# Layer 0 of four batches as fp32 matmuls, and new instruction orders in the first three pairs

### What is the reference?

```python
x = x + einsum('bct,bcd->bdt', x, L0_weights[itok_B_0_15])        # layer 0: x is 32 x 128 x 2048, a 128x128 matrix per batch
base   = einsum('btd,od->bto', x, W)                               # layer 1: W is 2048 x 2048
logits = einsum('btd,ed->bte', x, Wr) + one_hot(itok_B_0_7) * 5.0
topw, topi = top_k(logits, 2)
gates  = sum(one_hot(topi) * softmax(topw)[..., None], axis=-2)
lora   = einsum('bter,bte,eor->bto', einsum('btd,erd->bter', x, A), gates, B)
x = x + base + 2.0 * lora
```

### What does the change do?

The scales of the first four batches (`PLAIN = 4`) are still found, but neither x nor the matrix is split for them. The identity is added to the matrix in place (`plain_x`), and each 128x128 tile of layer 0 is one matmul of fp32 words. As x is not scaled there, the factor at the evacuation is taken from ones. The matrices of batches 0 and 1 are loaded from SyncE's queue in place of ScalarE's, the words of A ahead of the first weight chunks. The lists of calls of all four engines for the first three pairs are in new orders. Loads into the ring of x and of the matrices get the waits that the unsplit operands need. The pass that finds the sizes of x puts its unused output elsewhere in the ring for batches up to 4.

```diff
+PLAIN = 4
...
+        both_ones = sb("both_ones", [P, 2], F32)
...
             def load_matrix(b):
-                sp.wait_ge(wc_made, b - 1)
+                if b > 1:
+                    sp.wait_ge(wc_made, b - 1)
+                if 1 < b < PLAIN + 2:
+                    sp.wait_ge(raw_filled, 4 * (b - 1))
...
             def load_half(b, h):
+                if 2 < b < PLAIN + 2 and h == 0:
+                    sp.wait_ge(x_sums_in, 5 * b)
                 if b > 1:
                     sp.wait_ge(raw_filled, 4 * (b - 2) + 2 * h + 2)
...
             load_x(0)
+            sp.wait_ge(ids_in, 16)
+            load_matrix(0)
             load_x(1)
+            load_matrix(1)
+            sp.dma_start(a_words.rearrange("p (k n) -> p k n", n=ER), aT.rearrange("(k p) n -> p k n", p=P)
+                         ).then_inc(a_in, 16)
             load_chunk(0)
             load_chunk(1)
-            sp.dma_start(a_words.rearrange("p (k n) -> p k n", n=ER), aT.rearrange("(k p) n -> p k n", p=P)
-                         ).then_inc(a_in, 16)
...
             def layer0(b, gs=range(4)):
                 for g in gs:
                     n = 4 * b + g
-                    if g == 0:
-                        pe.wait_ge(wc_low_in, b + 1)
-                    pe.wait_ge(x_low_in, n + 1)
+                    if b < PLAIN:
+                        pe.wait_ge(wc_made, b + 1)
+                        pe.wait_ge(x_loaded[b % 2], 32 * (b // 2) + 32)
+                    else:
+                        if g == 0:
+                            pe.wait_ge(wc_low_in, b + 1 - PLAIN)
+                        pe.wait_ge(x_low_in, n + 1 - 4 * PLAIN)
...
                     for i in range(4):
-                        k = 4 * g + i
+                        if b < PLAIN:
+                            mm = nc.tensor.matmul(raw[n % 3][:, i * P:(i + 1) * P], x_words(b, g)[:, i * P:(i + 1) * P],
+                                                  wc_in[:, b % 2, :], start=True, stop=True)
+                            continue
                         for left, right in ((0, 0), (0, 1), (1, 0)):
...
             spread_w(2)
-            product(0, 0, M1)
-            turn_gated(0, 2, 3)
-            product(0, 0, M2)
-            route(1)
+            product(0, 0, M1, {2: lambda: turn_gated(0, 2, 3)})
+            product(0, 0, M2, {1: lambda: route(1)})
             product(0, 0, M6, {6: lambda: turn_gated(1, 2, 3)})
-            product(0, 0, M5, {3: lambda: turn_x(2, 2, 3), 5: lambda: spread_x(2)})
+            product(0, 0, M5, {4: lambda: turn_x(2, 2, 3), 5: lambda: spread_x(2)})
             product(0, 0, M7)
             turn_x(3, 2, 3)
-            product(0, 0, M4, {1: lambda: spread_x(3)})
-            layer0(2)
-            product(0, 0, M3, {6: lambda: layer0(3, (0,))})
+            layer0(2, range(0, 2))
+            spread_x(3)
+            product(0, 0, M4, {6: lambda: layer0(2, (2,))})
+            product(0, 0, M3, {2: lambda: layer0(2, (3,))})
+            layer0(3, range(0, 2))
             route(2)
-            layer0(3, range(1, 3))
+            layer0(3, range(2, 4))
...
-            act.wait_ge(ids_in, 16)
-            for b in range(2):
-                which = act.value_load(ids[0:1, 0, b:b + 1], min_val=0, max_val=S - 1)
-                act.dma_start(wc_in[:, b, :], w0[bass.ds(which, 1), :, :].rearrange("a c t -> (a c) t")
-                              ).then_inc(matrix_loaded[b], 16)
             bound_x(0)
             bound_x(1)
-            split_x(0)
+            split_a1(0)
             bound(0, 1)
-            split_x(1)
-            split_a1(0)
             split_a()
...
+            def plain_x(b):
+                dve.wait_ge(x_sums_in, 5 * b + 5)
+                dve.wait_ge(matrix_loaded[b % 2], 16 * (b // 2) + 16)
+                nc.vector.tensor_tensor(wc_in[:, b % 2, :], wc_in[:, b % 2, :], ident[:], ALU.add).then_inc(wc_made, 1)
...
-                    nc.vector.tensor_scalar(evac[:], x_prod[:], inv, DOWN, ALU.mult, ALU.mult).then_inc(evac_in, 1)
+                    nc.vector.tensor_scalar(evac[:], both_ones[:] if b < PLAIN else x_prod[:], inv, DOWN, ALU.mult,
+                                            ALU.mult).then_inc(evac_in, 1)
...
             top_x(0)
             join_x(0)
+            top_a()
             scale_x(0)
-            split_x(0)
+            plain_x(0)
             top_x(1)
             add_diagonal(0)
-            top_a()
             join_x(1)
             top_wr()
+            take_lang()
+            plain_x(1)
             scale_x(1)
-            split_x(1)
             join_w(0, A, 2)
+            low_a1(0, A11)
             scale_a()
-            take_lang()
-            split_a1(0)
             top_b()
+            low_a1(0, A12)
             diff_b()
...
```

More of the change, by code:

```diff
@@ L345, in _ @@
                 load_chunk(i)
-            sp.wait_ge(ids_in, 16)
             load_half(2, 0)
-            spill(0, A12)
-            spill(0, A11)
+            load_matrix(2)
             load_half(2, 1)
-            load_matrix(2)
+            spill(0, S1)
+            spill(0, A22)
+            store11(0, 0)
+            load_matrix(3)
             load_half(3, 0)
             load_half(3, 1)
-            load_matrix(3)
-            store11(0, 0)
+            spill(0, A11)
+            spill(0, A12)
@@ L356, in _ @@
+            load_half(4, 0)
+            load_half(4, 1)
+            spill(0, S2)
             spill(0, S4)
-            load_half(4, 0)
-            spill(0, S1)
-            load_half(4, 1)
             load_matrix(4)
-            spill(0, S2)
-            store12(0, 0)
             spill(0, S3)
             spill_gated(0)
+            load_matrix(5)
+            store22(0, 0)
+            load_half(5, 0)
             store21(0, 0)
-            store22(0, 0)
             spill(1, A11)
-            spill(0, A22)
@@ L369, in _ @@
-            load_half(5, 0)
+            store12(0, 0)
+            load_half(5, 1)
+            spill_gated(1)
+            spill(1, S1)
             spill(1, S3)
-            load_half(5, 1)
-            load_matrix(5)
+            load_half(6, 0)
             spill(1, A12)
-            load_half(6, 0)
+            load_matrix(6)
+            load_half(6, 1)
+            spill(2, A12)
+            spill(1, S2)
+            spill(1, S4)
             spill(1, A22)
-            spill(1, S4)
-            spill_gated(1)
@@ L378, in _ @@
             store11(0, 1)
[L379 to L384, removed]
             load_half(7, 0)
             load_half(7, 1)
+            store21(0, 1)
             load_matrix(7)
-            store21(0, 1)
-            spill(2, S3)
-            store22(0, 1)
+            spill(2, A11)
+            spill(2, S2)
             spill(2, S1)
             load_half(8, 0)
-            spill(2, S4)
@@ L394, in _ @@
[L394 to L405, removed]
+            load_half(8, 1)
+            store12(0, 1)
+            spill(2, A22)
+            store22(0, 1)
+            load_matrix(8)
+            load_matrix(9)
+            store11(0, 2)
@@ L406, in _ @@
+            spill_gated(2)
+            spill(3, A11)
+            load_half(9, 0)
+            spill(2, S3)
+            load_half(9, 1)
+            spill(2, S4)
             store21(0, 2)
             spill(3, S1)
+            spill(3, S3)
             store22(0, 2)
@@ L410, in _ @@
             spill(3, A22)
-            spill(3, A11)
+            spill(3, A12)
             for p in range(LATER, NP - 1):
@@ L666, in _ @@
             spread_x(1)
-            layer0(0, range(1, 3))
+            layer0(0, (1,))
             turn_w(0, 2, 0)
-            layer0(0, (3,))
+            layer0(0, range(2, 4))
             spread_w(0)
@@ L674, in _ @@
             spread_w(1)
+            layer0(1, (2,))
             route(0)
-            layer0(1, (2,))
+            layer0(1, (3,))
             turn_w(2, 2, 0)
-            layer0(1, (3,))
             spread_w(2)
-            product(0, 0, M1)
-            turn_gated(0, 2, 3)
-            product(0, 0, M2)
-            route(1)
+            product(0, 0, M1, {2: lambda: turn_gated(0, 2, 3)})
+            product(0, 0, M2, {1: lambda: route(1)})
             product(0, 0, M6, {6: lambda: turn_gated(1, 2, 3)})
-            product(0, 0, M5, {3: lambda: turn_x(2, 2, 3), 5: lambda: spread_x(2)})
+            product(0, 0, M5, {4: lambda: turn_x(2, 2, 3), 5: lambda: spread_x(2)})
@@ L686, in _ @@
             product(0, 0, M7)
             turn_x(3, 2, 3)
-            product(0, 0, M4, {1: lambda: spread_x(3)})
-            layer0(2)
-            product(0, 0, M3, {6: lambda: layer0(3, (0,))})
+            layer0(2, range(0, 2))
[3 more added lines that the diff above has]
+            layer0(3, range(0, 2))
             route(2)
-            layer0(3, range(1, 3))
-            product(0, 1, M1, {6: lambda: turn_gated(2, 4, 3), 7: lambda: (layer0(3, (3,)), route(3))})
@@ L694, in _ @@
```

(217 more changed lines are left out.)

### What does the profiler show before the change?

The page is one execution under the profiler, slowest core; times in us unless marked ns, Lnnn a source line. Parts: engine busy times, 40 slices in busy tenths (PEclk is TensorE's granted clock), DMA queues, the critical chain, the costliest instruction groups (busy, mean ns, idle before and its releaser), DMA issues.

```text
span 1580.2 us, 22915 instructions
## 1 busy us (share of the span) xinstructions
PE 1478.2 (94%) x8968; PEld 760.8 (48%) x8968; DVE 698.5 (44%) x1585; ACT 569.7 (36%) x1029; POOL 107.0 (7%) x161
## 2 busy tenths in 40 slices
PE   2468889999999999999999999999999999999999
PEld 2224445555555555555565544444444444444444
DVE  6976565777778677776777530000000000000000
ACT  6556565555555555554655410000000000000000
POOL 0000000111121111111211000000000000000000
PEclk9788999999999999999999999999999999999999
DMA  9104555654455445454544186334444444434441
GB/s 340 68 7 159 188 214 167 209 183 154 159 199 192 142 162 199 158 179 159 189 160 175 65 287 223 124 123 126 127 127 129 128 124 123 124 123 126 128 127 44
DMA packets 89549, 242.50 MB, mean 153 GB/s; under 512 B 10306, under 2 KB 18242, under 8 KB 89186
## 3 DMA queue, kind: packets, MB, share of 16 engines
q1 hardware_dynamic: 78994, 209.37, 39.5%
q0 software_dynamic: 10160, 31.53, 6.6%
q10 hardware_dynamic: 288, 0.13, 0.0%
HBM read 135.74 MB, written 105.25 MB: 153 GB/s over the span
## 4 chain that ended last, share of the span: by engine, by line
PE 50%; DVE 1%; ACT 1%; DMA 1%; issue 0%; SPq 0%; ACTq 0%; DVEq 0%
PE bank_x L615 15%; PE bank_z L615 13%; PE raw L615 10%; PE bank_y L615 6%; PE ps_ra L551 1%; PE bank_x L569 1%; PE raw L533 1%; PE bank_z L569 1%; PE bank_y L569 1%; PE raw L569 1%; DMA out<-full 1%; ACT wall L952 0%; DVE x_ring L1183 0%; ACT x_ring L762 0%; SPq L318 0%
## 5 line engine op out<-in xcount | busy, mean ns | idle before, releaser
L615 PE MATMUL bank_x<-wall,comb 128*128 128x512 f16 x2304 | 529.7, 386 | 26.0 <-DVE wall L1354 17.4
L615 PEld LDWEIGHTS bank_x<-wall,comb 128*128 128x128 f16 x2304 | 225.6, 99 | 297.0 <-issue 42.3
L615 PE MATMUL bank_z<-wall,comb 128*128 128x512 f16 x1536 | 346.4, 382 | 5.1 <-DVE wall L1354 4.7
L615 PEld LDWEIGHTS bank_z<-wall,comb 128*128 128x128 f16 x1536 | 150.1, 98 | 186.0 <-issue 8.6
L1340 DVE SCALAR_TENSOR_TENSOR out_sb<-bank_z,back,out_sb 128x512 f32<-128x512 f32 x32 | 23.9, 748 | 431.3 <-PE bank_z L569 431.3
L615 PE MATMUL bank_y<-wall,comb 128*128 128x512 f16 x768 | 179.6, 388 | 0.5 <-DVE wall L1354 0.5
L615 PE MATMUL raw<-wall,comb 128*128 128x512 f16 x768 | 171.0, 379 | 1.9 <-ACT out_sb L896 1.9
L774 ACT ACTIVATE x_ring<-x_ring,x_scale 128x512 f16<-128x512 f32 x128 | 88.4, 714 | 91.6 <-DVE x_ring L1183 82.8
L615 PEld LDWEIGHTS raw<-wall,comb 128*128 128x128 f16 x768 | 75.1, 98 | 92.7 <-issue 2.3
L615 PEld LDWEIGHTS bank_y<-wall,comb 128*128 128x128 f16 x768 | 73.9, 99 | 89.0 <-issue 6.8
L492 POOL DMA_DIRECT2D w_spill<-wall x112 | 76.3, 684 | 519.4 <-DVE wall L1380 514.4
(11 more groups left out here) (159 smaller groups left out, 1226.3 us busy)
## 6 DMA issues: line engine op xcount, KB each, us to landing
x_spill<-comb SPq DMA_DIRECT2D x105, 512.0 KB, 3.9
comb<-x_spill SPq DMA_DIRECT2D x105, 512.0 KB, 3.5
x_ring<-x SPq DMA_DIRECT2D x64, 512.0 KB, 5.5
out<-out_sb SPq DMA_DIRECT2D x111, 256.0 KB, 4.2
w_spill<-wall POOLq DMA_DIRECT2D x112, 128.0 KB, 2.4
wall<-w_spill SPq DMA_DIRECT2D x7, 2048.0 KB, 10.2
wall<-wT SPq DMA_DIRECT2D x8, 1024.0 KB, 12.8
wall<-wT POOLq DMA_DIRECT2D x8, 1024.0 KB, 5.5
```

What stands on the lines that cost most here:

```text
L615: mm = nc.tensor.matmul(into[:], left, tile[:, right * NQ:(right + 1) * NQ], start=(opens and k == 0 and part + right == 0), stop=(k == KH ...
```

### How fast was the old version?

| | |
|---|---|
| time, median of 3 runs | 1578.95 us (1576.88 to 1580.83) |
| the profiled execution's own time | 1581.99 us |
| its span | 1580.2 us |
| TensorE (PE) busy | 1478.2 us, 94% |
| VectorE (DVE) busy | 698.5 us, 44% |
| ScalarE (ACT) busy | 569.7 us, 36% |
| GpSimd (POOL) busy | 107.0 us, 7% |

### What happened to the run time?

New time over old: 0.9836, so faster.

The changed kernel takes 1552.56 us (median of 4 runs, 1551.63 to 1553.95), the one before 1579.89 us in the same comparison (4 runs). The ratio is 0.9836, with a 95% interval of 0.9814 to 0.9857: 27 us less. The profiled execution of the changed kernel took 1551.86 us, with a span of 1550.1 us.

What follows compares the result with a forecast made beforehand. VectorE, with ScalarE close behind, was taken to bound the first 150 us, with TensorE nearly always busy after. 1579 - 12 (splits) - 3 (orders, clock) + 3 (fp32 tiles) = 1567 us, 8 times in 10 between 1555 and 1577 us.

Steps and rivals of the forecast that it cites:

- VectorE sets the pace in the first 150 us: First 150 us: VectorE, with ScalarE close behind, was said to limit; VectorE busy 9.91 of 10 us from 60 to 70 us.
- The splits taken away bring 12 us, and the longer fp32 matmuls take 3 back: Batches 0 to 3: pair 0 ends 12 us earlier without splits of x; fp32 tiles cost 6 us, some 3 counting.
- the price of a tile: Layer 0, batches 0 to 3: an fp32 tile estimated at 0.3 us or a little more, against 0.21 us in f16.
- The new orders and a less interrupted clock bring 3 us: Beyond the 12 us for pair 0's earlier end, new orders and a less interrupted clock were put at 3 us more.
- The strongest way to a slower kernel: Layer 0: fp32 tile 0.85 us, 41 us more for 64 tiles, half idle, orders bring nothing: 1587 us; slower 0.07.

### Why was the prediction wrong?

The forecast was 1567 us, from 1555 to 1577 us; the kernel took 1552.56 us, 27 us less than before in place of 12. The main cause of the gain is the new orders of the four instruction streams in the first three pairs: with the f16 splits of all batches kept and only the orders new, the kernel took 1559.54 us beside 1577.78 us, 18.2 us less by the medians and 20.5 us by the ratio (0.987, 0.9825 to 0.9915, which is 13.4 to 27.6 us). The new order of SyncE's loads and stores is part of this set. The fp32 matmuls with the old orders took 1569.31 us, 8.7 us less by the ratio (0.9945, 0.9927 to 0.9963).

Point by point:

- "VectorE sets the pace in the first 150 us" held only in part. From 60 to 90 us VectorE was busy 9.66 to 9.95 of each 10 us, and it stayed 97% busy from 60 to 70 us after the change. But behind 90 us it had time to spare while TensorE still waited for it. In windows of 10 us of the kernel before, with TensorE first and VectorE third:

```profile
90.00:100.00 10.00, 7.59 (x56) 5.62 (x55) 3.78 (x13) 3.25 (x4) 0.00 (x0) 0.67 0.07 26
100.00:110.00 10.00, 8.32 (x38) 3.27 (x37) 6.79 (x11) 4.18 (x5) 0.00 (x0) 0.97 0.00 0
...
120.00:130.00 10.00, 7.17 (x28) 2.75 (x27) 6.32 (x10) 6.37 (x12) 0.00 (x0) 0.84 0.14 54
130.00:140.00 10.00, 8.35 (x71) 4.98 (x69) 6.25 (x19) 6.34 (x10) 0.00 (x0) 0.94 0.15 36
```

  There the order of the work set the waits, and not only its amount, and that is what the forecast passed over.
- "The splits taken away bring 12 us, and the longer fp32 matmuls take 3 back", so 9 us: 8.7 us were measured for both together, and no run takes the two apart. The sum came out near, though the price of a tile was too high and leant on the wrong row: it was put at 0.1 us more than three f16 matmuls, beside a mean of 297 ns that belongs to transposes of one column of 128 values, which show one record each where an fp32 matmul shows two. Over the same four batches the tiles took 16.3 us before and 20.3 us after, 0.06 us more each. For batches 2 and 3, which stand where TensorE has work behind them, the rows of layer 0 add up to 6.0 us before and 8.1 us after, so 2 us in place of 3. At the full clock eight fp32 tiles took 2.05 us, 0.256 us each; eight tiles of three f16 matmuls took 1.50 us. The Trainium skill (FP8 and Floating Point Precision, TensorE Precision Notes) says that true fp32 takes four passes through the array; as an estimate from that page, four passes of 128 columns at 2.4 GHz are 0.213 us. The trace agrees: with the old orders eight tiles took 2.00 us and sixteen 3.73 us, so each of the second eight added 0.216 us.
- "The new orders and a less interrupted clock bring 3 us" was the step that failed, and it was mis-sized by a factor of six or more: alone the orders brought 18.2 us, or 20.5 us by the ratio. The forecast counted busy time that disappears and did not go through the waits of TensorE one by one, asking for each whether work that was ready stood behind it in the list.

Where the orders gained, by the profiled runs (before, and orders alone). The steps below come to 23 us, as the profiled run of the kernel before is 4 us slower than its median:

- Up to the transpose inside M6 of pair 0 they gained 5.4 us (102.76 to 97.31 us). M1 began 5.7 us earlier (67.57 and 61.89 us) but then stood still for 8.8 us at the transpose of the gated values of batch 0, so M2 began 3.9 us later (76.35 and 80.28 us); from there on 9.4 us were won. The router matmuls of batch 1 stand inside M2 there and no longer behind it. ScalarE had waited 6.6 us for them and VectorE 6.0 us behind ScalarE. Moved ahead in the kernel before, this one call gave 5.1 us at that point and 3.6 us at the end (0.3 to 6.9 us by its interval).
- From there to the end of pair 0 they gained 11.1 us more (46.2 us of stage down to 35.1 us). M7 waited 4.58 us for weight pieces, as the split of x of batch 2, needed only later, stood ahead of them, and M7 then ran partly at the lower clock, 7.49 in place of 5.34 us. Two more waits of 2.83 and 3.06 us followed; 0.38 us is left of them, but a new one of 5.05 us for the largest value of batch 3 stands behind M7.
- Pair 1 gained nothing (69.6 and 69.5 us). Pair 2 gained 6.8 us (58.2 down to 51.4 us). Before, TensorE waited 3.4 us there for the parts of the gates, ahead of the largest value of batch 7; the clock stood at 0.66 from 227 to 237 us, and the next nine matmuls took 4.02 us where nine take 2.10 to 2.12 us at the full clock. With the new orders TensorE was busy through the whole of that pair at a clock of 1.00. That these are the causes in pair 2 is read from the two traces and was not tried alone.

Moves made one or two at a time in the old orders didn't bring it. With the router call and the weight pieces for M7 moved ahead in the old orders, M7 ended 6.3 us earlier than with the router call alone, but the kernel took 1572.98 us, only 1.1 us less by the ratios, within the noise. In place of the wait ahead of M7 one of 5.43 us stood at the next call in TensorE's list, which needed the largest value of batch 3. With a further such move it took 1577.62 us, with an interval that overlaps. In the new orders that wait is still there (5.05 us) where the splits are kept, but layer 0 of batch 2 fills the time behind it and M4 and M3 then run nearly without waits. Which further moves are needed for the remaining 14 to 16 us wasn't isolated; only the whole set, SyncE's order included, was shown to give them.

The strongest way to a slower kernel was a fourfold fp32 tile, 0.85 us. The 0.256 us measured at the full clock, and 0.317 us over all 64 tiles, rule it out.

### What carries over to other kernels?

Where several engines run fixed lists tied by semaphores, price a reordering by the waits of the engine that sets the end: for each one, look at what its producer did just before, and at what was ready behind the wait. Ask also whether the engine waited for is itself busy all the time: where it is not, its order can be the limit. Orders that leave TensorE no gap also give back the lower clock behind it: in one product here a 4.58 us wait cost 6.7 us. And test moves as a set too: a single one can hand its gain to the next call in the list, as the weight pieces moved ahead did here.

### What did the runs show of the hardware?

An fp32 matmul of 128x128 appears in the trace as two weight loads and two matmul records. All four rows below ran at the full clock (granted 1.00). First, layer 0 in fp32 with the old orders, sixteen tiles and eight:

```profile
124.93 3.73 PE L543 MATMUL raw<-wc_in,x_ring 128*128 128x128 f32 x32
...
142.36 2.00 PE L543 MATMUL raw<-wc_in,x_ring 128*128 128x128 f32 x16
```

Then the same in three f16 matmuls a tile, in the kernel before:

```profile
135.51 2.84 PE L533 MATMUL raw<-wc_parts,x_ring 128*128 128x128 f16 x48
...
152.43 1.50 PE L533 MATMUL raw<-wc_parts,x_ring 128*128 128x128 f16 x24
```

The fp32 tiles cost 1.3 times as much in rows of either length (3.73 against 2.84 us, 2.00 against 1.50 us). A weight load in fp32 took 192 ns and one in f16 about 98 ns. The row of sixteen fp32 tiles holds 32 loads, 6.1 us if they stood one behind the other, and took 3.73 us, so the loads overlap one another. Whether they or the matmuls set the pace of such a row isn't shown.
